# Turning the next batch's strips inside the first four layers, with all refills ahead of later column loads

## The diff under test

Strips 0 and 1 of the next batch are placed after groups 2 and 7 instead of after groups -8 and -1; strip 2 instead of strip 3 is turned at the end of the MEAN layer, and the later places shift by a few groups. In the queue, all eight refills and the first output store are issued directly behind row load 3, ahead of row loads 4 and 5 and column loads 3 and 4. It touches the batches from the third on (index 2) as they are prepared; the preparation of the second batch has the same places as before.

```diff
-STRIP_AT = [-8, -1, 8, 15, 21, 25, 28, 32, 36, 39, 43, 46, 50, 54, 57, 61]
+STRIP_AT = [2, 7, 15, 20, 23, 27, 30, 33, 37, 40, 43, 47, 50, 54, 57, 61]
 SECOND_STRIP_AT = [-1, 5, 15, 20, 23, 27, 30, 33, 37, 40, 43, 47, 50, 54, 57, 61]
-IN_FOLLOW, SECOND_IN_FOLLOW = 3, 2
+IN_FOLLOW, SECOND_IN_FOLLOW = 2, 2
...
-        order += fills[:2] + [("nat", k, 4), ("nat", k, 5)] + fills[2:4] + [("col", k, 3), ("col", k, 4)] + fills[4:]
-        order += outs[:1] + [("col", k, 5), ("col", k, 6)] + outs[1:] + [("nat", k, 6), ("nat", k, 7)]
+        order += fills + outs[:1] + [("nat", k, 4), ("nat", k, 5), ("col", k, 3), ("col", k, 4)] + outs[1:]
+        order += [("col", k, 5), ("col", k, 6), ("nat", k, 6), ("nat", k, 7)]
```

## The computation

```python
h = relu(layernorm(x)); x = x + K(adj, U) @ h         # K = 0.5*(adj+adj.T) * sigmoid(U@U.T), scaled by degree on both sides
h = relu(layernorm(x)); x = x + ((adj + I) @ h) / rowsum(adj + I)
h = relu(layernorm(x))                                # three graph convolutions
for l in 0, 1, 2:                                     # relu after the first two
    h = adj @ (h @ Wm[l].T) + h @ Ws[l].T + b[l]
x = x + h
h = relu(layernorm(x)); x = x + (adj @ h) / max(rowsum(adj), 1)
```

## The kernel as it stood

| | |
|---|---|
| median of 3 runs | 1979.4 us (1975.59 to 1979.62) |
| profiled execution | 1976.98 us, its span 1975.2 us |
| PE busy | 1853.6 us (94%) |
| DVE busy | 1082.4 us (55%) |
| ACT busy | 847.6 us (43%) |
| POOL busy | 464.4 us (24%) |
| bytes moved by DMA | 513.81 MB, mean 260 GB/s |
| 512 KB column load, median from issue to landing | 7.6 us |
| one strip's product (line 705, 8 matmuls) | 1.89 us |
| one pair of similarities (line 692, 4 matmuls) | 0.60 us |

### Profiler output for the unedited kernel

One profiled execution on the slowest core, in us unless ns is written; L12 is line 12 of the kernel. 1 busy time (PEld: TensorE's weight loads), 2 busy tenths in 40 slices (PEclk: granted clock), 3 DMA queues, 4 the chain that ended last, 5 costly groups with the idle time before them and its releaser, 6 DMA issues.

```text
span 1975.2 us, 26943 instructions
## 1 busy us (share of the span) xinstructions
PE 1853.6 (94%) x10024; PEld 761.4 (39%) x10024; DVE 1082.4 (55%) x1981; ACT 847.6 (43%) x1144; POOL 464.4 (24%) x1416
## 2 busy tenths in 40 slices
PE   5869999989999899989999899998999989999898
PEld 3423443334433344333443344433444334443332
DVE  6877546755465554746548365484644845454302
ACT  6853555325543355433554345532455334550000
POOL 3642233112331123211222123321123112330000
PEclk7989999999999899999999899999999999999999
DMA  9973798967889588895889958898688977868000
GB/s 306 314 227 115 248 292 271 403 227 256 279 286 409 182 260 289 305 395 179 270 285 327 369 190 268 269 355 302 218 293 256 373 289 240 276 216 351 1 1 11
DMA packets 387380, 513.81 MB, mean 260 GB/s; under 512 B 49330, under 2 KB 311474, under 8 KB 372914
## 3 DMA queue, kind: packets, MB, share of 16 engines
q1 hardware_dynamic: 352930, 394.50, 62.0%
q10 hardware_dynamic: 34320, 117.59, 14.7%
HBM read 390.40 MB, written 121.63 MB: 259 GB/s over the span
## 4 chain that ended last, share of the span: by engine, by line
PE 76%; DMA 14%; DVE 5%; issue 2%; POOL 1%; ACT 1%; DVEq 0%; POOLq 0%; ACTq 0%
PE pacc L761 47%; DMA col<-in_adj 13%; PE kacc L705 10%; PE unit L679 10%; PE unit L692 3%; PE pacc L738 2%; PE pacc L731 2%; PE pacc L714 1%; PE pacc L722 0%; DVE tmp L532 0%; DVE small L533 0%; PE kacc L714 0%; DMA aT<-in_L_gnn_U 0%; DVE small L530 0%; ACT unit L475 0%
## 5 line engine op out<-in xcount | busy, mean ns | idle before, releaser
L761 PE MATMUL pacc<-aT,stat 128*64 128x512 f32 x4096 | 944.7, 598 | 1.2 <-DVE stat L544 1.2
L761 PEld LDWEIGHTS pacc<-aT,stat 128*64 128x64 f32 x4096 | 275.4, 137 | 517.9 <-issue 517.9
L579 DVE TENSOR_TENSOR nat<-nat,col 128x1024 f32<-128x1024 f32 x224 | 270.1, 1224 | 353.3 <-ACT col L466 352.2
L466 ACT ACTIVATE col<-unit 128x1024 f32<-128x1024 f32 x224 | 229.5, 1025 | 425.8 <-PE unit L679 377.9
L586 DVE SCALAR_TENSOR_TENSOR nat<-nat,unit 128x1024 f32<-128x1024 f32 x228 | 269.4, 1218 | 171.1 <-ACT unit L475 171.0
L475 ACT ACTIVATE unit<-unit 128x1024 f32<-128x1024 f32 x246 | 238.0, 1006 | 257.8 <-PE unit L692 257.8
L679 PE MATMUL unit<-ident,col 128*128 128x128 f32 x1968 | 257.4, 284 | 66.3 <-DMA col<-in_adj 58.2
L402 POOL TENSOR_TENSOR tiny<-kdeg 128x1 f32<-128x1 f32 x128 | 37.6, 293 | 1191.5 <-DVE nat L586 1155.1
L679 PEld LDWEIGHTS unit<-ident,col 128*128 128x128 f32 x1968 | 221.4, 145 | 171.7 <-issue 131.7
L761 PE MATMUL pacc<-aT,hm 128*64 128x512 f32 x1024 | 243.8, 625 | 6.5 <-issue 6.5
L451 ACT ACTIVATE nat<-nat 128x1024 f32<-128x1024 f32 x230 | 240.7, 1054 | 0.3 <-DMA nat<-in_adj 0.3
(11 more groups left out here) (104 smaller groups left out, 1228.2 us busy)
## 6 DMA issues: line engine op xcount, KB each, us to landing
col<-in_adj SPq DMA_DIRECT2D x256, 512.0 KB, 7.6
nat<-in_adj SPq DMA_DIRECT2D x230, 512.0 KB, 5.0
turned_adj<-col ACTq DMA_DIRECT2D x224, 512.0 KB, 7.2
aT<-turned_adj SPq DMA_DIRECT2D x56, 2048.0 KB, 15.7
aT<-in_adj SPq DMA_DIRECT2D x26, 512.0 KB, 7.2
xb<-in_x SPq DMA_DIRECT2D x8, 512.0 KB, 11.2
out<-xb SPq DMA_DIRECT2D x16, 256.0 KB, 9.6
aT<-in_L_gnn_U ACTq DMA_DIRECT2D x1, 128.0 KB, 8.2
```

Source lines behind the costliest of these rows:

```text
L466: nc.scalar.activation(to, unit_pair(k, u)[:, :], ACT.Copy).then_inc(turned_ready, 1)
L579: nc.vector.tensor_tensor(rows, rows, turned_rows, ALU.add).then_inc(sum_ready, 1)
L761: mm = nc.tensor.matmul(pacc[g][e * C:(e + 1) * C, :], rows[:, t, :], tiles_of(aT[:, t, g * PAIR:(g + 1) * PAIR], e), start=(first and t = ...
```

## Expected

TensorE, busy nearly all the time, was taken to bound the kernel. Reaching the same work 4 us sooner plus half of 2.7 us slow-clock time gave 5.3 us times six boundaries, about 32 us: 1947 us, range 1928 to 1970.

## Measured

The kernel now needs 2.3% more time.

The changed kernel takes 2024.2 us (median of four runs, 2023.45 to 2024.94) against 1979.1 us: a ratio of 1.0232 with a 95% interval of 1.0214 to 1.025. It became 45 us slower; the forecast was 32 us faster.

The account below looks back on a forecast made before the run.

Parts of the forecast that it names:

- a load's place in the queue decides: At the batch boundaries: the DMA engines are saturated at about 405 GB/s, so queue order sets when a load lands.
- TensorE first needs unit 3's columns: At the boundary, after the MEAN layer's first group, eight groups, strip 0, row transposes and unit 2: needed at about 631.5.
- Some 20 MB stand ahead of unit 3's columns: In the boundary's queue since 587.1: at 405 GB/s the columns land near 636.7, leaving one wait of about 5 us.
- the boundary's gain of 4 us: At the boundary read: TensorE reaches the same work at 642.9 instead of 646.85, with 6.2 us still owed after the landing.
- Half of the slow-clock time: After the boundary's column wait: slow clock costs 2.7 us per boundary, half expected back after a shorter wait.
- Later strips follow the pattern that batch 0 already runs without a column wait: For strips after the boundary: their new places match batch 0's, which has no column wait; no cost was entered.
- The strongest way to a slower end: At the boundary: landing some 6 us late, wait 11 us, row loads 6 and 7 held, about 1990 us; slower 0.07.
- The boundary's gain, forecast at 32 us: Over six boundaries: 5.3 us saved at each, about 32 us in all; chance of a faster kernel 0.87.

## Afterwards

### Why the prediction was wrong

The main cause of the 45 us is a collision on VectorE, not anything at the boundary of the batches where the prediction looked. The change turns a strip after group 27 and the next after group 30, while the second half of the next batch's layer norm stays behind group 28, after the message copy of that group (VectorE's copy of a product out of TensorE's accumulator). VectorE worked these in their order: it idled 6.7 us in front of the copy, then ran the norm for 5.6 us, and only then added and multiplied the strip of group 27, whose PSUM tiles the strip of group 30 needs. TensorE waited 4.0 us in each of six batches, 24.0 us in all, and the matmuls after each wait ran slower: in the batch looked at, turning two units took 2.99 instead of 1.97 us and the next group 2.82 instead of 1.9 us, about 2 us more. With the norm half alone put back five groups, to 23, the changed kernel took 1985.5 us instead of 2024.2; put back one group, ahead of the copy, 1988.4 us. With the collision alone put into the kernel before, that one went from 1981.3 to 2008.0 us.

In the kernel before the strips around the norm stood at 25, 28 and 32. VectorE was still multiplying the strip of group 25 when the copy's input came, so it did not idle in front of the copy, and the gap of four groups behind 28 hid the norm: that strip's multiplications ended at 719.4 us and the next strip was turned at 721.5, without a wait.

```profile
708.42 0.69 DVE L624 COPY stat<-pacc 128x512 f32<-128x512 f32 x1
709.02 0.68 DVE L530 TENSOR_REDUCE small<-xb 128x8 f32<-128x512 f32 x1
...
718.20 1.22 DVE L586 SCALAR_TENSOR_TENSOR nat<-nat,unit 128x1024 f32<-128x1024 f32 x1
...
721.49 1.97 PE L679 MATMUL unit<-ident,col 128*128 128x128 f32 x16
```

The Trainium skill, page "Trainium Architecture — The Big Picture", section "Inside one NeuronCore", says that each engine has its own instruction stream and meets the others only through semaphores. The trace agrees: a copy that waited 6.7 us for TensorE held the norm and the multiplication behind it, though neither needed the copy.

Point by point:

- TensorE bounds the kernel, and at the boundary a load's place in the queue decides: right. With the new queue order and the old places of the strips, the wait at each boundary grew to 24.4 us.
- TensorE first needs unit 3's columns about 44 us after the first refill's issue (631.5 against 587.1): right. It was 598.87 to 642.95, 44.1 us.
- Some 20 MB stand ahead of unit 3's columns, so they land 49.6 us after the first refill's issue: mis-sized. The engines moved 22.1 MB in 54.0 us. The sum had left out column load 4, issued in the same breath, the store of unit 2, the second output and what was still in flight when the refills began. The wait was 9.9 us here, not 5. Before, TensorE's last column wait ended 59.8 us after the first refill's issue. That is 5.8 us sooner now, with 6.2 us of TensorE's work still owed, so the boundary's gain of 4 us came out as nothing. The periods from boundary to boundary bear this out: with the norm moved from 28 to 23 their mean was 239.0 us, against 238.9 before. The Trainium skill, page "DMA: Bandwidth & Descriptors", section "Issuing engines are not separate DMA queues", says that transfers started by different engines run on the same 16 DMA engines and interleave. The trace agrees: the stores that ScalarE issues, four of 512 KB between 595 and 660 us, have to be counted with SyncE's loads; together they filled the engines to a share of 1.01 to 1.07.
- Half of the slow-clock time, 1.35 us per boundary, comes back after a shorter wait: the reason was wrong, since the wait was not shorter. The granted clock was 0.57 and then 0.50 in the idle stretch, and the 16 matmuls behind it took 5.44 us against 5.38 before. Column waits rose from 50.9 to 61.4 us from 300 us on. The size came out near by luck: with the norm at 23 TensorE's busy time per period was 227.7 us against 229.0 before (means of five periods), but its column waits per period were 10.0 against 8.5 us, and that ate it.
- "Later strips follow the pattern that batch 0 already runs without a column wait": true as worded, and the step that failed, as it put the new places at no cost. The pattern of batch 0 had no column wait, but it had exactly the VectorE wait that came six times over: in the trace of the kernel before, VectorE idled 6.88 us in front of the same copy, and TensorE's turning at 232.91 us waited 4.00 us for the multiplication of line 586. That pattern was taken as free when only one kind of wait had been looked for in it. The two rows:

```profile
223.12 0.69 DVE L624 COPY stat<-pacc 128x512 f32<-128x512 f32 x1 [6.88 <-PE pacc L731]
...
232.91 3.35 PE L679 MATMUL unit<-ident,col 128*128 128x128 f32 x16 [4.00 <-DVE nat L586]
```

- The strongest way to a slower end, a landing 6 us later than summed with late row loads behind it, 1990 us: the landing was 4.4 us late against the 6 us named, and no wait for row loads followed. What the kernel takes without the collision, 1985.5 us, is near this; it was not the way in which the 45 us were lost.

So two steps missed. The collision, which the prediction put at nothing, cost 39 us (2024.2 against 1985.5 with the norm at 23). The boundary's gain, forecast at 32 us, did not come: even without the collision the kernel took 1985.5 us against 1981.3 of the kernel before beside it.

The profiled spans differ by 47.8 us: 24.0 are waits for the multiplication, 10.5 are longer column waits and 10.3 are longer busy time of TensorE for the same matmuls. With the norm at 23 that busy time was 1846.9 us, 6.7 less than before, so the collision's share of it is 17.0 us. The other 3 us lie ahead of the change: TensorE's wait in batch 0 ended at 232.91 us before and at 236.23 after, and up to there both kernels run the same schedule.

### What to carry to other kernels

When work is moved in a schedule, look not only at the place it leaves but at every place it lands: the distance between two strips that share a buffer has to cover what the in-order engine between them has queued, here a copy that waits and a norm of 5.6 us. When a new order copies a pattern that another part of the kernel already runs, read all waits of that part, not just those of the kind that is being fixed; what happens there once will happen in each period. And in a saturated queue, count every byte that is in flight until the landing, stores of other engines and the loads issued right behind included.

### What the runs showed of the hardware

- The price of a 4.0 us idle of TensorE was about 7 us: the granted clock in the 8.3 us from the next matmul on was 0.79, between its two levels of 1.0 (2.4 GHz) and 0.5 (1.2 GHz). With the wait removed by the norm at 23, the mean of five periods from boundary to boundary was 239.0 us instead of 245.9, 7.0 us for a 4.0 us wait; 2.7 us of it is TensorE's busy time (227.7 instead of 230.3 us per period). The Trainium skill, page "TensorE: Matmul & The Clock Gate", section "What's actually happening", says that the throttled state is the default and that activity releases it; the trace agrees, the clock was at 0.50 at the end of the long column wait (650.9 to 652.8 us) and at 1.00 from 10 us of work behind it on.
- The refills, loads and stores together ran at 417 to 421 GB/s for 44 us on end, with a DMA share of 1.01 to 1.02. With the old queue order at the new places, one queue entry that waited for TensorE left the engines at a share of 0.13 for 10 us, and some 10 us of refill waits followed, with a granted clock of 0.64 from 645 to 655 us.
